# Self-attention of a perceiver block reordered from token tiles to head groups, with the division on GpSimd

## What was changed

- Units go by head group: for each of the four key/value heads (whose four query heads make a group) the four token tiles follow, with 4, 2, 1 and 1 heads to a unit: 11 units a group, 44 in all, each at most 512 columns wide in one result bank.
- Only the first four projection tiles (keys 0 and 1, queries 0 and 1) come ahead of the loop. The next group's two query tiles are projected, rotated and split between the units of a group; in the last group Wo's products for the first three token tiles stand there instead.
- GpSimd multiplies each unit's probabilities by the inverse sum ahead of the turn; VectorE's division of the output is gone. Four buffers of probabilities in place of two.
- The value product has the values as its weights (each head's 64 columns twice, side by side) and the turned probabilities as its moving side, so its result is the turned output; the separate turning of the output is gone. High and low part are taken from it in 64-partition halves, once for each group and token tile.
- The scale of the scores goes into the queries' bias step, and the maximum is written negated, so its scaling by VectorE is gone.
- Whole units are moved from the result banks by ScalarE (even) and VectorE (odd), where both took one half.
- GpSimd splits Wo and two of the experts' pieces in parts between its divisions; the other four pieces are split at the start of the next stage.

```diff
-        self.q2 = at("q_hi_lo", 50, [P, HEADS, N], F32R)
+        self.q2 = at("q_hi_lo", 50, [P, 8, N], F32R)
...
-        self.v = at("values", 186, [P, NT, (KV + 1) * HD])
-        self.ap = [at(f"att_probs{s}", 191 + 4 * s, [P, 2, N]) for s in range(2)]
-        self.apt = [at(f"att_probsT{s}", 199 + 4 * s, [P, 2, N]) for s in range(2)]
-        self.ao = at("att_out", 24, [P, NT, HEADS * HD])
-        self.aoTh = [at(f"att_outT_hi{s}", 191 + 8 * s, [P, QT, P], F32R) for s in range(2)]
-        self.aoTl = [at(f"att_outT_lo{s}", 195 + 8 * s, [P, QT, P], F32R) for s in range(2)]
+        self.v = at("values", 186, [P, NT, KV * P])
+        self.ap = [at(f"att_probs{s}", 194 + 2 * s, [P, N]) for s in range(4)]
+        self.apt = [at(f"att_probsT{s}", 202 + 2 * s, [P, N]) for s in range(2)]
+        self.aoTh = at("att_outT_hi", 130, [P, QT, N], F32R)
+        self.aoTl = at("att_outT_lo", 66, [P, QT, N], F32R)
...
-    ln = s.ln2 = Norm(m, sem, "ln2", True, True, [4, 5, 6, 7])
+    ln = s.ln2 = Norm(m, sem, "ln2", True, True, [6, 7, 4, 5])
...
-    units = [(t, h, n) for t in range(NT) for n in [4 if t < 2 else 2] for h in range(0, HEADS, n)]
+    S_BANK, T_BANK, V_BANK, PROJ_BANK, ROT_BANK = 0, 2, 4, 6, 7
+
+    units = [(g, t, k, n) for g in range(KV) for t, n in enumerate((4, 2, 1, 1)) for k in range(0, HEADS // KV, n)]
...
-    tiles = [("k", c) for c in range(KV * HD // P)] + [("q", c) for c in range(QT)]
+    PER = AU // KV
+    tiles = [("k", 0), ("q", 0), ("q", 1), ("k", 1)] + [("q", c) for c in range(2, QT)]
+    EARLY = 4
+    proj_bank = [2, 3, 0, 1] + [PROJ_BANK] * (len(tiles) - EARLY)
+    rot_bank = [6, 7, 2, 3] + [ROT_BANK] * (len(tiles) - EARLY)
...
         @block.gpsimd
         def _(pool):
             zeros = m.const(C_ZERO).to_broadcast([P, D])
-            for j in range(len(tiles)):
+
...
+            def norm(u):
+                g, t, k, n = units[u]
+                w = (t + 1) * P
+                pool.wait_ge(inv, u + 1)
+                own = m.ap[u % 4][:, 0:n * w]
+                if n == 1:
+                    pool.tensor_scalar(own, own, m.arl[:, u % 4, 0:1], None, ALU.mult).then_inc(normed, 1)
+                else:
+                    own = own.rearrange("p (i w) -> p i w", i=n)
+                    pool.tensor_tensor(own, own, m.arl[:, u % 4, 0:n].unsqueeze(2).to_broadcast([P, n, w]),
+                                       ALU.mult).then_inc(normed, 1)
+
+            for j in range(EARLY):
+                biased_rest(j)
+                x_bias(j)
             pool.wait_ge(wo_loaded, 16)
-            for c in range(QT):
-                pool.tensor_tensor(m.woh[:, c, :], m.wo[:, c, :], zeros, ALU.add).then_inc(wo_hi, 1)
-            for c in range(QT):
-                pool.wait_ge(wo_hi, c + 1)
-                pool.tensor_tensor(m.wol[:, c, :], m.wo[:, c, :], m.woh[:, c, :].bitcast(F32), ALU.subtract).then_inc(wo_lo, 1)
-            for n in (1, 2, 3, 0, 4, 5):
-                pieces.pool_hi(pool, n, zeros)
-                pieces.lo(pool, n)
+            norm(0)
+            for u in range(AU):
+                if u + 1 < AU:
+                    norm(u + 1)
+                j = tile_at(u, 2, 5)
+                if j is not None:
+                    biased_rest(j)
+                if 6 <= u < 6 + QT:
+                    c = u - 6
+                    pool.tensor_tensor(m.woh[:, c, :], m.wo[:, c, :], zeros, ALU.add).then_inc(wo_hi, 1)
+                if 14 <= u < 14 + QT:
+                    c = u - 14
+                    pool.wait_ge(wo_hi, c + 1)
+                    pool.tensor_tensor(m.wol[:, c, :], m.wo[:, c, :], m.woh[:, c, :].bitcast(F32), ALU.subtract).then_inc(wo_lo, 1)
+                at = u - 3 * PER
+                if 0 <= at < 8:
+                    pieces.pool_hi_part(pool, at // 4, at % 4, zeros)
+                if 2 <= at < 10:
+                    pieces.pool_lo_part(pool, (at - 2) // 4, (at - 2) % 4)
...
+            def score(u):
+                g, t, k, n = units[u]
+                w = (t + 1) * P
+                pe.wait_ge(split_done, 3 if g == 0 else EARLY + 2 * g)
+                if u >= 2:
+                    pe.wait_ge(exped, u - 1)
+                elif u:
+                    pe.wait_ge(biased_hi, EARLY)
+                for i in range(n):
+                    q = m.q2[:, (HEADS // KV * g + k + i) % 8, t * P:(t + 1) * P]
+                    own = ps[:, S_BANK + u % 2, i * w:(i + 1) * w]
+                    pe.matmul(own, q, m.k2h[:, g, 0:w], start=True, stop=False)
+                    last = pe.matmul(own, q, m.k2l[:, g, 0:w], start=False, stop=True)
+                last.then_inc(scored, 1)
+
+            def turn(u):
+                g, t, k, n = units[u]
+                pe.wait_ge(normed, u + 1)
+                if u >= 2:
+                    moved(pe, u - 2)
+                else:
+                    pe.wait_ge(sined, u + 3)
+                for i in range(n * (t + 1)):
+                    last = pe.transpose(ps[:, T_BANK + u % 2, i * P:(i + 1) * P], m.ap[u % 4][:, i * P:(i + 1) * P], ident)
+                last.then_inc(turned, 1)
+
+            def value(u):
+                g, t, k, n = units[u]
+                q, w = out_of(u), (t + 1) * P
+                moved(pe, u)
+                if u == 0:
+                    pe.wait_ge(v_made, NT)
+                if k == 0 and q >= 2:
+                    pe.wait_ge(oT_lo, q - 1)
+                probs = m.apt[u % 2][:, 0:n * w].rearrange("p (i w) -> p i w", i=n)
+                out = ps[:, V_BANK + q % 2, k * P:(k + n) * P].rearrange("p (i w) -> p i w", i=n)
+                for key in range(t + 1):
+                    last = pe.matmul(out, m.v[:, key, g * P:(g + 1) * P], probs[:, :, key * P:(key + 1) * P],
+                                     start=key == 0, stop=key == t)
+                last.then_inc(valued, 1)
+
+            def weigh_out(t, chunks):
+                tok = slice(t * P, (t + 1) * P)
+                for c in chunks:
+                    if c == 0:
+                        pe.wait_ge(wo_lo, QT)
+                        pe.wait_ge(sined, len(tiles))
+                        pe.wait_ge(oT_lo, NT * (KV - 1) + t + 1)
+                    last = product(pe, ps[:, ln.banks[t], :], (m.aoTh[:, c, tok], m.aoTl[:, c, tok]),
+                                   (m.woh[:, c, :], m.wol[:, c, :]), c == 0, c == QT - 1)
+                if chunks[-1] == QT - 1:
+                    last.then_inc(wo_done, 1)
 
...
+            for j in range(2):
+                project(j, slice(N // 2, N), range(DC)).then_inc(projected, 1)
+            project(2, slice(0, N), range(DC)).then_inc(projected, 1)
+            project_v(0)
+            project_v(1)
+            rotate(0)
+            project_v(2)
+            rotate(1)
+            project_v(3)
+            project(3, slice(0, N), range(DC)).then_inc(projected, 1)
+            rotate(2)
+            score(0)
+            rotate(3)
...
+            OUT = [range(0, 3), range(3, 6), range(6, QT)]
             for u in range(AU):
+                g, i = u // PER, u % PER
+                turn(u)
                 if u + 2 < AU:
                     score(u + 2)
-                turn(u)
-                if u == AU - 1:
-                    turn_out(0)
-                    turn_out(1)
-                if u >= 1:
+                if g < KV - 1:
+                    a = EARLY + 2 * g
+                    if i in (0, 1):
+                        project_part(a, i)
+                    if i == 3:
+                        rotate(a)
+                    if i in (3, 4):
+                        project_part(a + 1, i - 3)
+                    if i == 6:
+                        rotate(a + 1)
+                elif 3 <= i < 9:
+                    weigh_out((i - 3) // 3, OUT[(i - 3) % 3])
+                elif i >= 9:
+                    weigh_out(2, OUT[i - 9])
+                if u:
                     value(u - 1)
             value(AU - 1)
-            pe.wait_ge(wo_lo, QT)
-            turn_out(2)
-            for t in range(NT):
-                pe.wait_ge(oT_lo, t + 1)
-                pe.wait_ge(out_made, AU)
-                for c in range(QT):
-                    last = product(pe, ps[:, 4 + t, :], (m.aoTh[t % 2][:, c, :], m.aoTl[t % 2][:, c, :]),
-                                   (m.woh[:, c, :], m.wol[:, c, :]), c == 0, c == QT - 1)
-                last.then_inc(wo_done, 1)
-                if t == 0:
-                    turn_out(3)
-                else:
-                    ln.tensor(pe, t - 1)
+            weigh_out(2, OUT[2])
+            ln.tensor(pe, 0)
+            ln.tensor(pe, 1)
+            weigh_out(3, range(QT))
+            ln.tensor(pe, 2)
...
+                for i in range(n):
+                    own = slice(i * w, (i + 1) * w)
+                    last = act.activation(m.ap[u % 4][:, own], ps[:, S_BANK + u % 2, own], ACT.Exp,
+                                          bias=m.anb[:, u % 4, i:i + 1],
```

(172 more changed lines are left out.)

177 lines of the change are left out of this document (57 added, 120 removed).

## The program it belongs to

```python
q = _rotary((x @ Wq + bq).reshape(b, s, NQ, D))      # 512 tokens, 16 heads of 64
k = _rotary((x @ Wk + bk).reshape(b, s, NKV, D))     # 4 heads
v = (x @ Wv + bv).reshape(b, s, NKV, D)
logits = jnp.einsum('bqhgd,bkhd->bhgqk', qg, k) * scale
logits = jnp.where(causal, logits, jnp.float32(-1e+30))
w = jax.nn.softmax(logits, axis=-1)
out = jnp.einsum('bhgqk,bkhd->bqhgd', w, v).reshape(b, s, NQ * D)
return out @ Wo + bo                                  # x is the layer-normed residual
```

## Baseline

| | us |
|---|---|
| median of 3 runs | 857.9 (857.56 to 860.38) |
| profiled execution, its own time | 858.24 |
| span of the profile | 856.3 |
| TensorE busy | 796.4 (93%) |
| VectorE busy | 545.7 (64%) |
| ScalarE busy | 429.4 (50%) |
| GpSimd busy | 348.8 (41%) |

### Profiler output for the unedited kernel

How to read it: one execution, slowest core, us unless ns; L and a number is a source line. 1 busy time by engine, 2 the same in 40 slices (tenths; PEclk the granted TensorE clock), 3 DMA queues, 4 the chain that set the end, 5 groups by cost and what they waited for, 6 DMA issues and landing times. The chain is left out here.

```text
span 856.3 us, 10858 instructions
## 1 busy us (share of the span) xinstructions
PE 796.4 (93%) x3894; PEld 663.0 (77%) x3894; DVE 545.7 (64%) x784; ACT 429.4 (50%) x715; POOL 348.8 (41%) x257
## 2 busy tenths in 40 slices
PE   4999999999999999999787587999999989999997
PEld 3887888888888887778675587988788768888785
DVE  5324444644454448977489989836365268999792
ACT  5446554555555547654355454632223236778470
POOL 1565444564457437972165995070000211113000
PEclk9999999999999999999999699999999989999999
DMA  8332232332333115420203200020024337999571
GB/s 329 102 96 74 93 92 90 99 98 99 99 98 99 50 50 222 172 99 1 99 1 119 77 2 1 1 100 0 1 99 148 117 129 271 370 359 371 217 278 50
DMA packets 22789, 104.29 MB, mean 122 GB/s; under 512 B 3024, under 2 KB 4304, under 8 KB 15312
## 3 DMA queue, kind: packets, MB, share of 16 engines
q1 hardware_dynamic: 22736, 103.59, 34.0%
HBM read 102.53 MB, written 1.05 MB: 121 GB/s over the span
## 5 line engine op out<-in xcount | busy, mean ns | idle before, releaser
L752 DVE TENSOR_TENSOR partial_max<-partial_max,banks 128x512 f32<-128x512 f32 x60 | 41.2, 687 | 147.1 <-PE banks L458 147.1
L683 POOL TENSOR_TENSOR ctxT_lo<-ctxT,ctxT_hi 128x512 fp32r<-128x512 f32 x64 | 82.8, 1294 | 89.9 <-ACT ctxT_hi L565 89.8
L994 DVE TENSOR_TENSOR piece_lo<-piece,piece_hi 128x2048 fp32r<-128x2048 f32 x48 | 111.6, 2358 | 10.1 <-ACT piece_hi L984 9.9
L683 POOL TENSOR_TENSOR ctx_lo<-ctx,ctx_hi 128x512 fp32r<-128x512 f32 x64 | 84.5, 1320 | 74.6 <-ACT ctx_hi L569 74.4
L456 PE MATMUL banks<-g_hi,ctxT_hi 128*128 128x512 f32 x256 | 100.8, 394 | 3.8 <-DVE g_lo L835 2.8
L501 PE MATMUL banks<-probsT_hi,ctx_hi 128*128 128x512 f32 x256 | 100.8, 394 | 0.6 <-issue 0.4
L457 PE MATMUL banks<-g_hi,ctxT_lo 128*128 128x512 f32 x256 | 100.1, 391 | 0.0
L458 PE MATMUL banks<-g_lo,ctxT_hi 128*128 128x512 f32 x256 | 100.1, 391 | 0.0
L503 PE MATMUL banks<-probsT_lo,ctx_hi 128*128 128x512 f32 x256 | 99.8, 390 | 0.0
L502 PE MATMUL banks<-probsT_hi,ctx_lo 128*128 128x512 f32 x256 | 99.7, 389 | 0.0
L984 ACT ACTIVATE piece_hi<-piece 128x2048 fp32r<-128x2048 f32 x48 | 90.0, 1916 | 2.5 <-DMA piece<-in_pieces 2.5
(11 more groups left out here) (252 smaller groups left out, 1912.4 us busy)
## 6 DMA issues: line engine op xcount, KB each, us to landing
piece<-in_pieces SPq DMA_DIRECT2D x54, 1024.0 KB, 4.9
ctxT<-in_ctxT SPq DMA_DIRECT2D x32, 512.0 KB, 3.6
ctx<-in_ctx SPq DMA_DIRECT2D x32, 512.0 KB, 3.2
w_qv<-in_W_qv SPq DMA_DIRECT2D x4, 1024.0 KB, 5.6
w_q<-in_Wq SPq DMA_DIRECT2D x1, 2048.0 KB, 8.1
w_o<-in_Wo SPq DMA_DIRECT2D x1, 2048.0 KB, 8.5
x_res<-in_x SPq DMA_DIRECT2D x2, 512.0 KB, 4.4
out<-x_res SPq DMA_DIRECT2D x4, 256.0 KB, 2.2
```

Source lines behind the costliest of these rows:

```text
L683: return pool.tensor_tensor(out, raw, hi.bitcast(F32), ALU.subtract)
L752: dve.tensor_tensor(part, part, ps[:, score_bank(n), :], ALU.max).then_inc(maxed, 1)
L994: eng.tensor_tensor(lo[:, :, :], raw[:, :, :], hi[:, :, :].bitcast(F32), ALU.subtract).then_inc(self.lo_made[n % self.SLOTS], 1)
```

## Forecast, written ahead of the run

Self-attention was taken as a VectorE-bound front, then a TensorE-bound rear, which the change mixes. 34 us ahead of the loop, 128 for 44 units and about 7 behind gave 169, 8 less than now: 850 us, 832 to 868.

## Timing with the edit

New time over old: 1.0418, so slower.

The changed kernel took 894.18 us (median of 4, 893.54 to 895.6) where the kernel before took 858.0: a ratio of 1.0418, 95% interval 1.0395 to 1.0441. The span of its profile is 891.7 us, 35.4 more than before.

A forecast was written before the change was run, and what follows sets the result against it.

The forecast's parts named there:

- 34 us to the first turn: Self-attention ahead of the unit loop: three tiles rotated and split first, 34 us, with 14 us of TensorE idling.
- 7 behind the last turn: End of the self-attention stage, behind the unit loop: about 7 us of the stage's 169.
- The 28 us of idling and 5 us of stretched work: TensorE in self-attention, 427 to 580: the most to win, with a few us of output turning, about 37 us.
- the pace of a unit: Self-attention's unit loop: 2.9 us for each of 44 units, 128 us, with rotary, splits and Wo's pieces in the same queues.
- single times behind it: Each unit's chain in self-attention: maximum 691 ns, exponential 683, division on GpSimd near 1,092.
- The strongest way to slower: Self-attention's units: GpSimd on every chain and in-order extras make 3.3 us each, 18 us more, 868 us; slower 0.27.
- the scaling of the maximum that it wanted to take from VectorE: VectorE in self-attention: removing this scaling, 10.8 us for the two-head units alone.

## Review

### Why the prediction was wrong

The forecast was 850 us, 8 less than before; measured were 894.18, 36 more. For the self-attention stage it added up 34 us to the first turn (the transposing of the first unit's probabilities; a unit is some heads of one token tile), 128 for the 44 units and 7 behind the last turn: 169. Measured were 41.4, 148.0 and 13.0: 202.4, where the kernel before took 177.1. Another 9.6 us arose in the next stage, which the sum left out.

**Main cause, 25.3 of the profile's 35.4 us: the self-attention stage has more waits between engines, and no engine in it is full.** TensorE's idle time rose from 32.5 to 54.9 us there, while its busy time rose by 3 us only. Among the 44 units TensorE was busy for 78%, GpSimd 72%, VectorE 64%, ScalarE 49%. The 28 us of idling and 5 us of stretched work that the forecast wanted to win stayed: TensorE's mean granted clock in the stage was 0.91, after 0.93.

**The step that failed first is the pace of a unit.** It was put at 2.9 us: 2.5 for the chain of two units in flight (maximum, exponential, division, with mask, score and turn) and a little for what else stands in the queues. It measured 3.4 (148 us for 44), 20 us more in all. Two of the single times behind it were right: the maximum took 691 ns and the exponential 688. The division, put near 1,092, took 1,040 in 12 units but 1,563 or 1,243 in the 32 units of one head. Making those shorter by 0.4 to 0.5 us brought the units from 148.4 to 146.9 us, with 4.5 us less idle time of TensorE; so that price is the smaller part of the 20.

What was wrong was to add a small surcharge for the rest, as though one chain set the pace and the rest only delayed it now and then. Two chains of waits run through the same in-order queues: exponential, inverse, division and turn of each unit; and bias, rotation, split and first score of the query tiles that are projected between the units. When TensorE no longer waited for the division, the units took 150.6 us; when it no longer waited for those tiles, 146.9; with neither wait, 138.2, with every instruction still executed. With VectorE's inverse moved behind the next maximum as well, they took 131.3, close to the forecast's 128. So each chain alone sets nearly the same pace, and the 29.5 us that TensorE shows as waits for GpSimd's division are where the waiting appears, not what removing the division's wait gives back. Leaving the six query tiles out took 30 us off, 22 of it TensorE's work and 8 its idle time.

Part of these results is TensorE's clock. With the division's wait cut, TensorE idled 31.0 us in place of 32.7 while its work took 119.6 us in place of 115.7, at a mean granted clock of 0.89 in place of 0.96; with the shorter divisions it idled 28.2 us, but its work took 118.7 at 0.92. The run with neither wait kept 0.96, and its idle time fell to 25.4 us (18.8 with the inverse moved), so its gain is not the clock's.

**The strongest way to slower was named near the right pace, but is half borne out in its mechanism.** It said that GpSimd on every unit's chain and the extras in the in-order queues would make 3.3 us a unit, 868 us in all. The pace came out at 3.4. The extras in the queues are borne out by the runs above. GpSimd's place on the chain alone is not: taking it off the chain left the units at 150.6 us. Putting a further GpSimd instruction of 0.67 us ahead of each division made the units 16.2 us slower, but 9.2 of that were TensorE's own work, longer at a mean granted clock of 0.91 in place of 0.96, and GpSimd had 28 us more to do, so that run does not separate the chain from GpSimd's load.

**Two more terms were sized too small.** To the first turn 34 us were allowed, 14 of them idle; 41.4 were taken, 19.5 of them idle, and TensorE's work took 21.9 at a mean granted clock of 0.75. It waited 8.1 us for the first score's split and 7.8 for the first division. The first inverse stood in VectorE's queue behind the split of another tile and the next unit's maximum; without the division's wait the first turn came 7.3 us earlier. Behind the last turn 7 us were allowed and 13.0 taken, 12.3 of them TensorE's work.

**One term was missing: the next stage, 9.6 us.** The change moved the splitting of four weight pieces on GpSimd from the units into the next stage, where VectorE's short steps stand on the path. Steps of 0.17 and 0.43 us took 4.55 and 4.05, each until a GpSimd instruction ended, and TensorE waited 7.7 us for VectorE. With GpSimd's 4.6 us instructions cut into four the 4.55 us step took 1.00 and the kernel gained 5.0 us. The Trainium skill, "SBUF — State Buffer", section "SBUF: two separate sides", states that GpSimd's instructions and certain ones of VectorE (in a two-port mode, or with two SBUF operands) share a pair of ports as an exclusive lock: whichever starts first has it for the whole instruction, and the other blocks. The trace agrees, with 4.55 us against 1.00, and against 0.17 with GpSimd idle; not every VectorE step was held: one that reads a result bank took 0.67 us beside the same GpSimd instructions and 0.68 without them. The forecast sought gain and loss inside the stage alone. Yet the scaling of the maximum that it wanted to take from VectorE already showed the hold-up: 675 ns in the mean for two elements a partition, where the shortest took 168.

**What stays open.** Without the two waits and with the inverse moved, the units still took 131.3 us against TensorE's 112.5 of work in that stretch; what holds the rest was not tried. VectorE is held up by GpSimd among the units too (the low parts of a query tile took 1,146 ns in the mean, 685 at the shortest; 1,056 in the mean before), and no run took that out. Of the next stage's 9.6 us, the shorter instructions gave back 4.1 there. That smaller units hide less latency is likely (a late unit before carried 16 value matmuls, one now 8, with two in flight in both), but no run changed the size of units or the number in flight, so which part of the change made the units slower than the old order is not shown.

### What to carry to other kernels

Where no engine is full, do not price the change by the largest wait: where several chains of waits run side by side, it only shows which of them ended last, and here removing it gave nothing until another went too. Count how many engines a unit passes and how many units are in flight, and treat every instruction that other work puts into those queues as part of the chain. When a cut wait gives nothing back, look at idle time and granted clock apart. When work moves to another engine or stage, look at what runs beside it there: long GpSimd instructions belong where VectorE has no short steps on the path, or should be cut into short ones. A row in which a step on a few elements takes far longer in the mean than at its shortest is a sign of that.

### What the runs showed of the hardware

- GpSimd's multiplication by a per-partition scalar was slower than the two-operand form with a broadcast operand: 1,563 against 1,041 ns at 512 columns, 1,243 against 828 at 384.
- GpSimd's power of minus one on one element a partition took 670 ns, VectorE's reciprocal 162.
- Beside long GpSimd instructions some VectorE steps were held until one ended (a 128x4 multiplication 4.55 us for 0.17, a 128x512 cast 4.05 for 0.43), others not (a maximum over 32 columns 0.19 us, a multiplication that reads a result bank 0.67, as without them).
- With the division's wait cut TensorE idled 31.0 us among the units against 32.7, at a mean granted clock of 0.89 against 0.96, and its matmuls took 119.6 us against 115.7.
